# Counting the sources by lane on GpSimd in place of an identity product

## The chip, the cores and the metric

The kernel runs on one core of a Trainium2 chip. The engines of a core each work through a program of their own and wait for one another by semaphores: TensorE (PE in the profile, its weight loads PEld), VectorE (DVE), ScalarE (ACT), GpSimd (POOL) and SyncE (SP, which issues transfers). The metric is the device time of one execution in microseconds, as the median of several runs.

## The reference

Four graph layers run one after the other over 6250 nodes with 128 features and 100000 edges, each followed by a residual addition and a layer norm. The edges (`src`, `dst`) are the same in all four, and it is these alone that the change has to do with.

```
edge_index = jnp.stack([src, dst])
x = _layernorm(x + _L0_gnn_ref(x, edge_weight, ..., edge_index), axis=-1)          # GCN
x = _layernorm(x + _L1_gnn_ref(x, src, dst, ...), axis=-1)                          # GAT
x = _layernorm(x + _L2_gnn_ref(x, node_type_8, src, dst, edge_type_8, ...), axis=-1)  # HGT
x = _layernorm(x + _L3_gnn_ref(x, edge_index, ...), axis=-1)                        # gated messages, summed by src
```

Each layer gathers rows by one end of its edges and sums them by the other, for example in the first:

```
msg = norm[:, None] * h[src]
agg = jax.ops.segment_sum(msg, dst, num_segments=num_nodes)
```

## The kernel before

The 6250 nodes are 49 tiles of 128 (`NT` = 49, `P` = 128). So that each layer can sum by tile, the kernel first sorts the edges into chunks, once by destination and once by source. It does so on the chip, in three stages at its start: the edges are loaded and transposed (up to line 304), they are counted (lines 345 to 498), and each gets its place (up to line 745). The four layers follow and are most of the time.

The change is in the counting stage. The edges lie in `UC` = 784 columns of 128 lanes, and the stage takes 8 columns in a turn, `UG` = 98 turns. A node number is split into a tile number (`hi`, 0 to 48) and a place in the tile (`lo`, 0 to 127). In each turn VectorE makes three one-hot tables in bf16 with the helper `hots` (line 342 in the profile, whichever table it is): `s_hot`, 49x8 columns wide, for the tile of the source; `hi_hot`, 49x8, for the tile of the destination; `lo_hot`, 128x8, for the place of the destination. All three compare two operands in SBUF, the fixed row `iota_rep` and the keys of the turn's 8 columns.

TensorE then makes nine products. At line 470 it multiplies `s_hot` by the identity (`ident16`) and adds the result to `s_counts`, a PSUM bank of 392 columns; over the 98 turns that bank so becomes the count of edges by source tile and column place, for each lane apart. At line 472 eight products of 49 columns add up the count of destinations, `d_counts`. Products with `zeros` open and close the two sums (lines 463, 464, 475 and 476).

The tables lie in two buffers (`b` = 0 and 1). Two semaphores set the order: `nodes` counts the turns whose tables are ready, and `free` the turns whose products are done. VectorE may write the tables of turn n once the products of turn n - 2 are done. The helper `turns` writes turns 0 and 1 out and loops over the other 48 pairs. GpSimd has one iota in this stage (line 367) and is idle for the rest of it.

Behind the loop VectorE splits the edge weights into three parts and fills a buffer (lines 404 to 411), waits for `hist_done`, and then works out from the two counts where each tile's chunks begin (lines 414 to 452). `s_counts` is read there three times: summed at line 415, scanned at line 416, and subtracted at line 451.

The stage behind this one has the same three tables in each of its turns (line 342 again), while GpSimd issues scattered writes there (line 739). The layers' gathers are issued by GpSimd too (line 783), and in the layer norms GpSimd takes a power of seven columns (line 885).

Of the kernel before, what the change touches and what calls it, by code (L numbers as in the profile page):

```python
# [9 lines left out]
ALU = mybir.AluOpType  # L10
# [7 lines left out]
P = 128  # L18
NT = -(-N // P)
# [7 lines left out]
UG = UC // 8  # L27
# [37 lines left out]
def settle(eng):  # L65

    eng.nop(nofuse=True)


def turns(eng, count, body):  # L70

    body(0)
    with eng.Fori(1, count) as k:  # L73
        body(k)


def need(eng, sem, value):

    if not isinstance(value, int) or value > 0:
        eng.wait_ge(sem, value)  # L80
# [7 lines left out]
def bcast_mid(ap, n):  # L88
    return ap.unsqueeze(1).to_broadcast([ap.shape[0], n] + list(ap.shape[1:]))


def build(nc, t, out):
    ctx = ExitStack()
    with ctx:
# [5 lines left out]
        def sem(name):  # L100
            stage_sems.append(nc.alloc_semaphore(name))
            return stage_sems[-1]
# [55 lines left out]
        def bank(b, n=512, parts=P):  # L158
            return ps[0:parts, b * 512:b * 512 + n]
# [35 lines left out]
        e_in = {}  # L195
# [120 lines left out]
        def part(n, dt=F32):  # L316

            nonlocal sort_top
            if sort_top <= AT_Q < sort_top + n:
                sort_top = AT_BUF  # L320
            sort_top += n
            assert sort_top <= KEYS_AT, sort_top
            ap = arena[:, sort_top - n:sort_top]
            return ap if dt == F32 else ap.bitcast(dt)
# [3 lines left out]
        s_lo16, s_hi16 = (arena[:, AT_Q + PLACES * SC + i * SC // 2:AT_Q + PLACES * SC + (i + 1) * SC // 2].bitcast(BF16) for i in range(2))  # L328
# [4 lines left out]
        ident16 = part(P // 2, BF16)  # L333
        zeros = part(P)
# [5 lines left out]
        def hots(ap, keys, n, count):  # L340

            return nc.vector.tensor_tensor(ap, iota_rep[:, 0:count, :], bcast_mid(keys[:, bass.ds(8 * n, 8)], count), ALU.is_equal)
# [3 lines left out]
        lo_hot = part(8 * P, BF16).rearrange("p (b l i) -> p b l i", b=2, i=8)  # L346
        hi_hot = part(8 * NT, BF16).rearrange("p (b l i) -> p b l i", b=2, i=8)
        s_hot = part(8 * NT, BF16).rearrange("p (b l i) -> p b l i", b=2, i=8)
        w_rest = part(UC)
        hi_int = [part(UC).bitcast(I32) for _ in range(2)]  # L350
        fill = part(JC * 16 * 4)
# [7 lines left out]
        iota_ci = part(SC).bitcast(I32)  # L359
        split, filled, fill_set, iota_done, nodes, free, hist_done, base_v, base_p = (sem("h_" + n) for n in (  # L360
            "split", "filled", "fill_set", "iota_done", "nodes", "free", "done", "base_v", "base_p"))
        s_counts, d_counts = bank(0, 8 * NT), bank(1, NT)
        SIZED, PICKS = 3, 3
        with nc.Block() as block:
            @block.gpsimd
            def _(pool):
                nc.gpsimd.iota(iota_ci, [[1, SC]], base=0, channel_multiplier=0).then_inc(iota_done, 1)

            @block.sync
            def _(sp):  # L370
# [10 lines left out]
            def _(dve):  # L381
# [13 lines left out]
                def body(k):  # L395
                    for b in range(2):
                        n = 2 * k + b
                        need(dve, free, n - 1)
                        hots(s_hot[:, b], s_hi16, n, NT)
                        hots(hi_hot[:, b], d_hi16, n, NT)  # L400
                        hots(lo_hot[:, b], d_lo16, n, P).then_inc(nodes, 1)
                turns(dve, UG // 2, body)

                step(nc.vector.tensor_copy(w_part[:, 0], e_in["wgt"]))
# [5 lines left out]
                dve.wait_ge(iota_done, 1)  # L410
                step(nc.vector.tensor_copy(iota_c, iota_ci))
                dve.wait_ge(hist_done, 1)
                step = Chain(dve, base_v)
                step(nc.vector.tensor_copy(counts, d_counts))
                step(nc.vector.tensor_reduce(s_lanes, s_counts.rearrange("p (l i) -> p l i", i=8), AX.X, ALU.add))
# [38 lines left out]
            @block.tensor  # L454
            def _(pe):
                pe.wait_ge(split, 4)

                def tile_counts():
                    for j in range(2):
                        last = nc.tensor.matmul(ps[:, 2560 + j * 512:2560 + min(SC, (j + 1) * 512)], ones[0:NT, :],  # L460
                                                tile_ge[0:NT, j * 512:min(SC, (j + 1) * 512)], start=True, stop=True)
                    return last
                nc.tensor.matmul(s_counts, zeros[:, 0:P], e_in["src"][:, 0:8 * NT], start=True, stop=False, skip_group_check=True)
                nc.tensor.matmul(d_counts, zeros[:, 0:P], zeros[:, 0:NT], start=True, stop=False, skip_group_check=True)

                def body(k):
                    for b in range(2):
                        n = 2 * k + b
                        pe.wait_ge(nodes, n + 1)
                        nc.tensor.matmul(s_counts, ident16, s_hot[:, b].rearrange("p l i -> p (l i)"), start=False, stop=False, skip_group_check=True)  # L470
                        for i in range(8):
                            last = nc.tensor.matmul(d_counts, lo_hot[:, b, :, i], hi_hot[:, b, :, i], start=False, stop=False, skip_group_check=True)
                        last.then_inc(free, 1)
                turns(pe, UG // 2, body)
                nc.tensor.matmul(s_counts, zeros[:, 0:P], e_in["src"][:, 0:8 * NT], start=False, stop=True, skip_group_check=True)
                nc.tensor.matmul(d_counts, zeros[:, 0:P], zeros[:, 0:NT], start=False, stop=True, skip_group_check=True).then_inc(hist_done, 1)
                pe.wait_ge(base_v, 2)
                nc.tensor.matmul(bank(7, NT), ones[:, :], s_lanes, start=True, stop=True)
                nc.tensor.matmul(bank(1, NT), before[:, :], s_lanes, start=True, stop=True)
                nc.tensor.matmul(bank(2, NT), ones[:, :], counts, start=True, stop=True)  # L480
                nc.tensor.matmul(bank(3, NT), before[:, :], counts, start=True, stop=True).then_inc(base_p, 1)
                pe.wait_ge(base_v, SIZED + 4)
                nc.tensor.matmul(ps[0:NT, 2048:2049], size_row[0:1, :], ones[0:1, 0:1], start=True, stop=True)
                nc.tensor.matmul(ps[0:NT, 2049:2050], n_chunks[0:1, :], ones[0:1, 0:1], start=True, stop=True).then_inc(base_p, 1)
                pe.wait_ge(base_v, SIZED + 8)
                nc.tensor.matmul(ps[0:NT, 2050:2051], moved[0:NT, :], ones[0:NT, 0:1], start=True, stop=True)
                nc.tensor.matmul(ps[0:NT, 2051:2052], goes_before[0:NT, :], ones[0:NT, 0:1], start=True, stop=True)
                nc.tensor.matmul(ps[:, 2112:2112 + NT], ones[0:NT, :], moved[0:NT, :], start=True, stop=True).then_inc(base_p, 1)
                pe.wait_ge(base_v, SIZED + 14)
                nc.tensor.matmul(ps[:, 2176:2176 + NT], iota_part[0:NT, 0:1].to_broadcast([NT, P]), rank_hot, start=True, stop=True)  # L490
                tile_counts().then_inc(base_p, 1)
                pe.wait_ge(base_v, SIZED + 19)
                nc.tensor.matmul(ps[0:NT, 2049:2050], n_chunks[0:1, :], ones[0:1, 0:1], start=True, stop=True).then_inc(base_p, 1)
                pe.wait_ge(base_v, SIZED + 21)
                nc.tensor.matmul(ps[0:NT, 2050:2051], moved[0:NT, :], ones[0:NT, 0:1], start=True, stop=True)
                nc.tensor.matmul(ps[:, 2112:2112 + NT], ones[0:NT, :], moved[0:NT, :], start=True, stop=True).then_inc(base_p, 1)
                pe.wait_ge(base_v, SIZED + 25)
                tile_counts().then_inc(base_p, 1)
# [24 lines left out]
        begun, lo_hot, hot_c, hi_in, keyed, recs_in, hot_up, hot_T, hot_w, s_hot, s_picked, s_done, s_run, weighed, counted, run_set, found, ranked, picked, deg_done = (  # L523
            sem("d_" + n) for n in ("begun", "lo_hot", "hot_c", "hi_in", "keyed", "recs_in", "hot_up", "hot_T", "hot_w", "s_hot", "s_picked", "s_done", "s_run",
                                    "weighed", "counted", "run_set", "found", "ranked", "picked", "deg_done"))
# [2326 lines left out]
```

## Time and profile before

| what | value |
|---|---|
| median of 3 runs | 7801.36 us (7799.61 to 7806.23) |
| profiled execution, its own time | 7784.23 us |
| its span in the trace | 7782.4 us |
| granted TensorE clock, mean of the span | 0.764 |
| busy: PE, DVE, ACT, POOL | 65%, 60%, 42%, 63% |
| counting loop, first to last table | 45.72 to 178.56 us |
| TensorE's granted clock in it | 0.50 |

The span runs from the first instruction to the last that the profile shows. A busy share is a mean over stages that differ in what limits them; the counting loop is under 2% of the span and has to be read by itself. A row of the timeline gives the start, the length, the engine, the line, the operation with its output and inputs, and how many instructions of one kind it stands for (x6); in brackets how long the engine was idle before it, and what ended that. Starts and lengths of TensorE's products overlap, since they are pipelined.

### The profile page before, as it was taken

To read this page: it belongs to the slowest core of one execution; us is meant where nothing else is said; L and a number is where in the kernel's file an instruction comes from. 1 tells how busy PE (TensorE), PEld (TensorE's weight loads), DVE (VectorE), ACT (ScalarE), POOL (GpSimd) and SP (SyncE) were. 2 spreads that over 40 slices of the span, in tenths; PEclk is the share of its full clock that TensorE was granted. 3 is DMA by queue.
4 is the path that set the end of the run, shared out by engine and by line. 5 is a ranking of instruction groups with operands and counts; after the bars stand their busy time and mean duration, and the time that the engine had idled before them with its cause. 6 is when DMAs were issued, how large, how long until landed. Compare 5 with 4: busy or idle time off the path is not lost. (4 is left out here: it accounts for less than half of the span.)

```text
span 7782.4 us, 118192 instructions
## 1 busy us (share of the span) xinstructions
PE 5056.4 (65%) x26286; PEld 3797.9 (49%) x26287; DVE 4680.0 (60%) x12672; ACT 3285.9 (42%) x7820; POOL 4926.9 (63%) x4975
## 2 busy tenths in 40 slices
PE   6777775666665777772555547865666666677774
PEld 4555654444454555551444444435555543555553
DVE  7666664555555687774445545435666666566666
ACT  0222221444444455540444434435666641555553
POOL 0677775777776777774777770037777700777774
PEclk5665666888887888885666668977777777999887
DMA  0222221222223222233666672457777722666665
GB/s 27 59 53 54 55 53 47 54 55 55 54 55 47 53 55 55 55 53 89 181 180 178 182 164 83 146 169 220 231 226 227 218 74 77 210 201 200 202 202 139
DMA packets 818177, 921.29 MB, mean 118 GB/s; under 512 B 120930, under 2 KB 657002, under 8 KB 817706
## 3 DMA queue, kind: packets, MB, share of 16 engines
q0 software_dynamic: 198144, 441.54, 22.7%
q1 hardware_dynamic: 403498, 368.52, 16.0%
q10 hardware_dynamic: 216320, 109.07, 4.8%
q14 instruction: 166, 1.36, 0.1%
q8 instruction: 49, 0.80, 0.0%
HBM read 724.85 MB, written 193.87 MB: 118 GB/s over the span
## 5 line engine op out<-in xcount | busy, mean ns | idle before, releaser
L783 POOL DMA_INDIRECT arena<-t,stage_idx x3328 | 3266.1, 981 | 1249.3 <-issue 990.6
L822 PE MATMUL ps<-arena 128*128 128x128 f32 (+2 forms) x8320 | 1802.8, 378 | 767.0 <-DMA arena<-t,stage_idx 632.5
L822 PEld LDWEIGHTS ps<-arena 128*128 128x128 f32 x8320 | 1586.3, 258 | 1031.5 <-issue 929.4
L831 DVE TENSOR_TENSOR arena<-arena,ps 128x512 f32 (+2 forms) x1040 | 835.5, 803 | 731.1 <-PE ps L822 661.0
L739 POOL DMA_INDIRECT d_rec<-arena x784 | 782.1, 998 | 441.5 <-issue 244.8
L2664 POOL DMA_INDIRECT arena<-t,stage_idx x832 | 828.9, 996 | 297.0 <-issue 224.8
L819 PE MATMUL ps<-int_tmp 128*128 128x512 bf16 (+1 forms) x1664 | 555.9, 402 | 627.4 <-DVE arena L831 345.7
L1861 PE MATMUL ps<-arena 128*128 x2496 | 390.5, 293 | 581.4 <-DVE arena L2087 326.0
L1263 PE MATMUL ps<-arena 128*128 128x416 f16 x3328 | 718.1, 367 | 0.0
L1195 ACT ACTIVATE arena<-arena 128x128 f16<-128x128 f16 x1664 | 662.3, 480 | 7.1
L1861 PEld LDWEIGHTS ps<-arena 128*128 128x128 f32 (+1 forms) x2496 | 343.8, 203 | 638.9 <-issue 617.4
L819 PEld LDWEIGHTS ps<-int_tmp 128*128 128x128 bf16 x1664 | 152.6, 112 | 751.2 <-DVE arena L831 417.0
L1766 ACT ACTIVATE arena<-iota_row,stage_lw 128x128 f32<-128x128 f32 x1664 | 508.8, 388 | 6.9
L1220 DVE TENSOR_SCALAR arena<-iota_row,stage_lw 128x128 f32<-128x128 f32 x1664 | 474.7, 365 | 55.4 <-DVE stage_lw L1212 51.1
L700 PE MATMUL ps<-arena 128*128 128x49 f32 x1568 | 322.4, 386 | 249.4 <-DVE arena L591 249.2
L885 POOL TENSOR_TENSOR small<-small,neg_half 128x7 f32<-128x7 f32 x21 | 31.1, 1482 | 713.0 <-DVEq L870 713.0
L700 PEld LDWEIGHTS ps<-arena 128*128 128x128 f32 x1568 | 312.6, 304 | 292.6 <-issue 221.3
L2697 ACT ACTIVATE arena<-iota_row,small 128x128 f32<-128x128 f32 x832 | 254.6, 389 | 452.7 <-PE ps L822 452.4
L1263 PEld LDWEIGHTS ps<-arena 128*128 128x128 f16 x3328 | 317.1, 108 | 217.3 <-issue 58.7
L2761 DVE TENSOR_TENSOR arena<-ps,arena 128x512 f32<-128x512 f32 x208 | 143.8, 691 | 435.4 <-DMA arena<-t,stage_idx 388.6
L2107 DVE TENSOR_TENSOR arena<-ps,arena 128x512 f32<-128x512 f32 x208 | 135.7, 687 | 308.5 <-DMA arena<-t,stage_idx 266.6
L1231 DVE TENSOR_SCALAR arena<-arena 128x832 f16<-128x832 f16 x832 | 313.8, 438 | 0.0
(445 smaller groups left out, 8259.1 us busy)
## 6 DMA issues: line engine op xcount, KB each, us to landing
spill<-arena ACTq DMA_DIRECT2D x208, 512.0 KB
arena<-spill SPq DMA_DIRECT2D x208, 512.0 KB, 5.2
arena<-t,stage_idx POOLq DMA_INDIRECT x4160, 3.4
arena<-d_loT SPq DMA_DIRECT2D x208, 256.0 KB, 4.6
arena<-s_loT SPq DMA_DIRECT2D x104, 512.0 KB, 4.8
arena<-key_d SPq DMA_DIRECT2D x98, 512.0 KB
t<-arena SPq DMA_DIRECT2D x98, 512.0 KB, 3.0
d_rec<-arena POOLq DMA_INDIRECT x784
```

What stands on the lines that cost most here:

```text
L700: last = nc.tensor.matmul(pick_bank(b)[:, i * NT:(i + 1) * NT], at_loT[:, b, i * EC:(i + 1) * EC], run, start=True, stop=True)
L739: pool.indirect_dma_start(out=d_rec[:, :], out_offset=bass.IndirectOffsetOnAxis(ap=row[:, 8 * b + i:8 * b + i + 1], axis=0), in_=recs_st[: ...
L783: pool.indirect_dma_start(out=rows[r][:, i, :], out_offset=None, in_=table, in_offset=bass.IndirectOffsetOnAxis(ap=stage_idx[:, 8 * r + i: ...
L819: nc.tensor.matmul(half[:, :, 0:self.width], zeros16[:, 0:P], self.blank, start=True, stop=False, skip_group_check=True)
L822: return nc.tensor.matmul(self.banks[i // 4][:, bass.ds(self.slot[i], self.width)], weights, rows, start=False, stop=False, skip_group_che ...
L831: nc.vector.tensor_tensor(at, at, got, ALU.add).then_inc(self.added, 1)
L1195: last = nc.scalar.activation(at_r[:, b, a, j], far[:, b, j], ACT.Relu, bias=place_st[:, b, 2 + 2 * a, j:j + 1], scale=place_st[:, b, 3 + ...
L1220: one_hot = nc.vector.tensor_scalar(at[:, s, :], iota_row[:, :], lw_st[:, s, 0:1], lw_st[:, s, 1:2], ALU.is_equal, ALU.mult)
L1263: nc.tensor.matmul(place_bank(a, z), at_r[:, b, a, j], at_q[:, b, j, z * Q_W:(z + 1) * Q_W], start=False, stop=False, skip_group_check=True)
L1766: last = nc.scalar.activation(at[:, b, i], iota_row[:, :], ACT.Abs, bias=minus_lo[:, 8 * b + i:8 * b + i + 1])
L1861: last = nc.tensor.matmul(looked_up(b, z)[:, (i - 4 * z) * tab_w:(i - 4 * z + 1) * tab_w], hot_T[:, b, i * P:(i + 1) * P], source[:, bass. ...
L2664: pool.indirect_dma_start(out=rows[:, i, :], out_offset=None, in_=t4, in_offset=bass.IndirectOffsetOnAxis(ap=stage_idx[:, i:i + 1], axis=0 ...
```

## The change

GpSimd keeps `s_counts` in SBUF and adds `s_hot` to it in each turn. Semaphore `s_ones` counts the `s_hot` tables that are ready, `s_added` the additions that are done (and the memset ahead of them). VectorE makes `s_hot` first in a turn; it waits for the addition of turn n - 2 ahead of it, and for `free` only ahead of `hi_hot`. Both waits are put on an instruction of their own (`settle`). TensorE's identity product and the zero products for `s_counts` are gone.

```
--- before.py
+++ after.py
@@ -346,6 +346,7 @@
+        s_counts = part(8 * NT)
...
-        s_counts, d_counts = bank(0, 8 * NT), bank(1, NT)
+        d_counts = bank(1, NT)
+        s_ones, s_added = sem("h_s_ones"), sem("h_s_added")
...
             @block.gpsimd
             def _(pool):
                 nc.gpsimd.iota(iota_ci, [[1, SC]], base=0, channel_multiplier=0).then_inc(iota_done, 1)
+                nc.gpsimd.memset(s_counts, 0.0).then_inc(s_added, 1)
+
+                def body(k):
+                    for b in range(2):
+                        n = 2 * k + b
+                        pool.wait_ge(s_ones, n + 1)
+                        pool.wait_ge(s_added, n + 1)
+                        nc.gpsimd.tensor_tensor(s_counts, s_counts, s_hot[:, b].rearrange("p l i -> p (l i)"), ALU.add).then_inc(s_added, 1)
+                turns(pool, UG // 2, body)
...
                 def body(k):
                     for b in range(2):
                         n = 2 * k + b
+                        need(dve, s_added, n)
+                        settle(nc.vector)
+                        hots(s_hot[:, b], s_hi16, n, NT).then_inc(s_ones, 1)
                         need(dve, free, n - 1)
-                        hots(s_hot[:, b], s_hi16, n, NT)
+                        settle(nc.vector)
                         hots(hi_hot[:, b], d_hi16, n, NT)
                         hots(lo_hot[:, b], d_lo16, n, P).then_inc(nodes, 1)
                 turns(dve, UG // 2, body)
...
                 dve.wait_ge(hist_done, 1)
+                dve.wait_ge(s_added, UG + 1)
...
-                nc.tensor.matmul(s_counts, zeros[:, 0:P], e_in["src"][:, 0:8 * NT], start=True, stop=False, skip_group_check=True)
                 nc.tensor.matmul(d_counts, zeros[:, 0:P], zeros[:, 0:NT], start=True, stop=False, skip_group_check=True)
...
                         pe.wait_ge(nodes, n + 1)
-                        nc.tensor.matmul(s_counts, ident16, s_hot[:, b].rearrange("p l i -> p (l i)"), start=False, stop=False, skip_group_check=True)
                         for i in range(8):
                             last = nc.tensor.matmul(d_counts, lo_hot[:, b, :, i], hi_hot[:, b, :, i], start=False, stop=False, skip_group_check=True)
                         last.then_inc(free, 1)
                 turns(pe, UG // 2, body)
-                nc.tensor.matmul(s_counts, zeros[:, 0:P], e_in["src"][:, 0:8 * NT], start=False, stop=True, skip_group_check=True)
```

On VectorE, the last turn of the counting loop and the loop's end, as it stood. `L342` is `hots`; a row `ISA` is an instruction that only waits or sets registers. The list names a semaphore by the first name that its number had, and `edge_f` is here what the code calls `free`.

```order
L342 ISA [waits edge_f]
L342 TENSOR_TENSOR arena<-arena 128x392
L342 ISA
L342 TENSOR_TENSOR arena<-arena 128x392
L342 ISA
L342 TENSOR_TENSOR arena<-arena 128x1024
L73 REGISTER_ALU
L73 COMPARE_AND_BRANCH
```

The same turn now:

```order
L342 ISA [waits h_s_added]
L342 TENSOR_TENSOR arena<-arena 128x392
L342 ISA [waits edge_f]
L342 TENSOR_TENSOR arena<-arena 128x392
L342 ISA
L342 TENSOR_TENSOR arena<-arena 128x1024
L73 REGISTER_ALU
L73 COMPARE_AND_BRANCH
```

The wait for TensorE has moved behind the first table, and a wait for GpSimd stands ahead of that one.

On TensorE, the loop over pairs of turns, as it stood (line 470 is the identity product, line 472 the eight for the destinations; line 73 is the loop itself):

```order
L470 MATMUL ps<-arena 128x392
L472 MATMUL ps<-arena 128x49 x8
L469 REGISTER_ALU
L470 MATMUL ps<-arena 128x392
L472 MATMUL ps<-arena 128x49 x8
L73 REGISTER_ALU
L73 COMPARE_AND_BRANCH
```

And on GpSimd, where the stage had only the iota of its first row, what it has now (line 377 is the addition, with two turns ahead of the loop and two in it):

```order
L369 IOTA arena 128x832
L370 MEMSET arena 128x392
L377 TENSOR_TENSOR arena<-arena 128x392 [waits h_s_added,h_s_ones] x2
L73 UNCONDITIONAL_BRANCH
L73 ISA
L377 TENSOR_TENSOR arena<-arena 128x392 [waits h_s_added,h_s_ones]
L375 REGISTER_ALU
L377 TENSOR_TENSOR arena<-arena 128x392 [waits h_s_added,h_s_ones]
L73 REGISTER_ALU
L73 COMPARE_AND_BRANCH
```

TensorE's loop keeps only its rows of eight products, and one addition on GpSimd stands for each row of line 470.

## Rows read from the trace of the kernel before

**Rows 1.** The page: its head and the busy time of each engine.

```profile
span 7782.4 us, 118192 instructions
...
PE 5056.4 (65%) x26286; PEld 3797.9 (49%) x26287; DVE 4680.0 (60%) x12672; ACT 3285.9 (42%) x7820; POOL 4926.9 (63%) x4975
```

**Rows 2.** Timeline, VectorE where the counting loop begins (start, length in us).

```profile
45.72 2.39 DVE L342 TENSOR_TENSOR arena<-arena 128x392 bf16<-128x392 bf16 x6
```

**Rows 3.** Timeline, one pair of turns late in the loop, and its end.

```profile
171.90 2.39 DVE L342 TENSOR_TENSOR arena<-arena 128x392 bf16<-128x392 bf16 x6 [0.32 <-PE ps L472]
...
173.20 0.51 PE L470 MATMUL ps<-arena 128*128 128x392 bf16 x1 [0.33 <-DVE arena L342]
...
173.50 0.93 PE L472 MATMUL ps<-arena 128*128 128x49 bf16 x8
...
174.61 2.39 DVE L342 TENSOR_TENSOR arena<-arena 128x392 bf16<-128x392 bf16 x6 [0.33 <-PE ps L472]
...
177.32 1.24 DVE L342 TENSOR_TENSOR arena<-arena 128x392 bf16<-128x392 bf16 x3 [0.33 <-PE ps L472]
...
178.48 0.56 DVE L404 CAST arena<-arena 128x784 bf16<-128x784 f32 x1
...
187.28 0.58 DVE L411 CAST arena<-arena 128x832 f32<-128x832 int32 x1
```

**Rows 4.** Windows, the counting loop: busy us of each engine, then PEclk.

```profile
45.70:178.00 132.30, 117.10 (x872) 85.16 (x873) 118.29 (x294) 0.00 (x0) 0.00 (x0) 0.50 0.00 0
```

**Rows 5.** Groups by form, 45 to 185 us: busy us, mean ns, idle.

```profile
L342 DVE TENSOR_TENSOR arena<-arena 128x1024 bf16<-128x1024 bf16 x98 | 67.2, 686 | 0.0
L342 DVE TENSOR_TENSOR arena<-arena 128x392 bf16<-128x392 bf16 x196 | 62.2, 360 | 14.0 <-PE ps L472 12.5
```

**Rows 6.** Timeline, VectorE and GpSimd in the stage behind the counting.

```profile
629.80 1.23 DVE L342 TENSOR_TENSOR arena<-arena 128x392 bf16<-128x392 bf16 x3
...
630.42 1.16 POOL L739 DMA_INDIRECT d_rec<-arena  x1 [0.30 <-issue]
630.95 0.77 DVE L603 TENSOR_TENSOR arena<-arena 128x1176 bf16<-128x1176 bf16 x1
```

**Rows 7.** Timeline, VectorE at the end of the counting stage.

```profile
211.30 0.56 DVE L451 TENSOR_TENSOR arena<-arena,ps 128x392 f32<-128x392 f32 x1
211.90 0.57 DVE L452 TENSOR_TENSOR arena<-arena 128x392 f32<-128x392 f32 x1
```

**Rows 8.** Groups by form, GpSimd, whole span.

```profile
L885 POOL TENSOR_TENSOR small<-small,neg_half 128x7 f32<-128x7 f32 x21 | 31.1, 1482 | 713.0 <-DVEq L870 713.0
...
L2239 POOL TENSOR_TENSOR inv<-inv,neg_half 128x49 f32<-128x49 f32 x1 | 8.2, 8227 | 96.0 <-POOLq L107 96.0
...
L367 POOL IOTA arena<- 128x832 int32 x1 | 0.8, 822 | 36.2 <-POOLq L107 36.2
L255 POOL IOTA int_tmp<- 128x128 int32 x1 | 0.2, 229 | 0.4 <-ACTq L214 0.4
```

**Rows 9.** Timeline, VectorE's copies and GpSimd's gathers in the first layer.

```profile
1355.74 0.17 DVE L769 COPY stage_idx<-d_src 128x8 int32<-128x8 int32 x1
...
1364.49 0.94 POOL L783 DMA_INDIRECT arena<-t,stage_idx  x1 [0.30 <-PE ps L822]
1365.03 0.40 DVE L769 COPY stage_idx<-d_src 128x8 int32<-128x8 int32 x1
...
1384.90 0.94 POOL L783 DMA_INDIRECT arena<-t,stage_idx  x1 [0.30 <-PE ps L822]
1385.53 0.31 DVE L769 COPY stage_idx<-d_src 128x8 int32 x1
```

**Rows 10.** Timeline, VectorE and GpSimd in the last layer norm.

```profile
7741.20 1.48 POOL L885 TENSOR_TENSOR small<-small,neg_half 128x7 f32<-128x7 f32 x1 [5.42 <-DVEq L870]
7741.28 1.09 DVE L2796 TENSOR_TENSOR arena<-arena 128x896 f32<-128x896 f32 x1 [0.21 <-DVE small L869]
7742.40 1.09 DVE L2797 TENSOR_TENSOR arena<-arena 128x896 f32<-128x896 f32 x1
```

## The prediction

> **What bounds the kernel now.** I read the page first: the span is 7782.4 us, and no engine is busy for more than 65% of it [rows 1], so what the change is worth is read from the stretch that it edits. That stretch is the counting loop of 98 turns, which the timeline shows from its first comparison at 45.72 us [rows 2] to the end of its last one, 177.32 + 1.24 = 178.56 us [rows 3]: 132.84 us, or 1.355 us a turn, 1.7% of the span. The windows view of it has VectorE busy for 118.29 of 132.30 us, TensorE for 117.10, GpSimd not at all, and TensorE at a granted clock of 0.50, its 1.2 GHz level [rows 4]. Neither engine alone explains 1.355 us, and the timeline says why. VectorE makes six one-hot tables (two turns) in 2.39 us [rows 2], and late in the loop still the same six, idling 0.32 us for TensorE ahead of them [rows 3]. The view that groups instructions by form has the sum: VectorE idled 14.0 us ahead of its 392-column tables, 12.5 us of it for line 472 [rows 5]. The ring is this one: a turn on VectorE (half of 2.39 us, 1.20 us), 0.10 us to TensorE, TensorE's nine products from 173.20 to 174.43 us (1.23 us), 0.18 us back to VectorE at 174.61 us; 2.71 us from 171.90 us for two turns, because the tables lie in two buffers [rows 3].
>
> **What the change removes.** One of TensorE's nine products in each turn, the 128x392 one at line 470. Its record is 0.51 us long, but the first of the eight others starts 0.30 us behind it [rows 3], so TensorE's turn falls from 1.23 to 0.93 us. The table of sources no longer waits for TensorE either. The ring is then hi and lo tables (0.360 + 0.686 us alone [rows 5], about 0.96 us with their overlap), 0.10 us, 0.93 us and 0.18 us: 2.17 us for two turns. That is under two turns of VectorE, so the ring is no longer the limit and VectorE's own work is. The trace has a turn of the same three tables in the next stage, with one separate wait between them: 1.23 us [rows 6]. So 98 x 1.23 = 120.5 us, and the loop would win 12.3 us, if GpSimd cost nothing. The zero products ahead of and behind the loop (lines 463 and 475) win nothing: VectorE works on from 178.48 to 187.28 + 0.58 = 187.86 us beside the latter [rows 3]. The counts then come from SBUF in place of PSUM; the two 128x392 subtractions and additions at lines 451 and 452, one with PSUM and one without, took 0.56 and 0.57 us [rows 7], so that is nothing either.
>
> **What it adds.** 98 additions on GpSimd, 128x392, f32 plus bf16, and one memset, which lies beside VectorE's first 8 us of the stage. No GpSimd addition stands in the trace. The nearest rows are its iotas: 229 ns for 128 columns and 822 ns for 832 [rows 8], so 0.842 ns a column over a fixed 121 ns; at 392 columns that is 0.45 us for one stream of written columns, the lower end. The powers are the other end: 1482 ns for 7 columns and 8227 ns for 49 [rows 8], 161 ns a column, 63 us at 392, which is the price of a power and not of an addition (98 of them would take 6.2 ms). I go by the iota, the row it is nearer to, with two streams (0.78 us) to three (1.11 us: two read, one written), and take 0.95 us. The Trainium skill ("GPSIMD Engine Reference", section 3.1) gives 4497 ns for an addition of 2048 f32 columns; as an estimate in proportion 0.86 us here, by which the sum below would be about 9 us smaller.
>
> The addition also waits for the addition before it, and its successor on GpSimd is only the next addition, so nothing else is queued behind that wait. Between two GpSimd instructions the trace has 0.30 us of issue [rows 6]. Alone, GpSimd would need 0.95 + 0.30 = 1.25 us a turn, beside VectorE's 1.23: an even race, with two turns of slack from the two buffers.
>
> **The step on which the sign hangs** is whether the two engines can work at once. Rows that say they hold each other up: a copy of 128x8 on VectorE takes 0.17 us at 1355.74 us, but the one at 1365.03 us takes 0.40 us and ends at 1365.43 us, with the GpSimd instruction of 1364.49 us; the one at 1385.53 us takes 0.31 us and ends at 1385.84 us, again together with GpSimd's [rows 9]. The other way round, GpSimd's issue of a transfer, 0.94 us in rows 9, takes 1.16 us beside a 128x1176 product of VectorE [rows 6]. Rows that say they don't: in the last stage a VectorE product of two 128x896 operands, both in SBUF, takes 1.09 us both beside a GpSimd power of 1.48 us and behind it [rows 10], but that power reads only 7 columns; and the three tables of rows 6 keep their 1.23 us beside a GpSimd instruction that moves next to no columns. All three tables read two operands from SBUF, and VectorE is to make them without a pause, so here GpSimd streams 392 columns twice against an engine that is always reading. The Trainium skill ("SBUF — State Buffer", section "Who interferes with whom") says that a VectorE instruction with two SBUF inputs and a GpSimd instruction that reads SBUF exclude one another for the whole instruction; the 1.09 us of rows 10 don't bear out "whole", while the copies that end with GpSimd's instruction do. By the rule a turn is the sum of both engines' work, as priced next; without it 1.23 us.
>
> I forecast that they take turns. A turn is then 1.23 us of VectorE plus 0.95 us of GpSimd, plus the overlap lost where GpSimd cuts in (the tables take 2 x 0.360 + 0.686 = 1.41 us apart and 1.23 us together, two joints, 0.09 us each): 2.27 us. TensorE's 2.17 us for two turns hides under it. (2.27 - 1.355) x 98 = +90 us. Behind the loop VectorE waits for the last addition, which hides under its 9.3 us of work up to 187.86 us [rows 3]. The profiled execution took 7784.23 us, 1.8 us more than its span; the median of the runs is 7801.36 us, 17 us above it, and I put the difference on the median: 7801 + 90 = 7891 us. With 0.78 and 1.11 us for the addition the turn is 2.10 and 2.43 us, +73 and +105 us: 7874 to 7907 us for this case.
>
> **Rivals.** First, no exclusion and a GpSimd that keeps up: the ring opens and VectorE sets 1.23 to 1.26 us a turn, -12 to -9 us, 7789 to 7792 us. For it: rows 10. Against it: the copies of rows 9.
>
> Second, no exclusion, but GpSimd is the bound: its addition with two streams, three or a little more, 0.30 us of issue and the wait for its own last addition (a semaphore between engines costs 0.10 to 0.18 us here) give 0.78 + 0.30 = 1.08 us up to 1.11 + 0.30 + 0.18 = 1.59 us. It decides from 1.355 us on; at its end it costs 0.235 x 98 = 23 us, and if mixing bf16 with f32 adds a fourth stream (1.44 + 0.48 = 1.92 us) 55 us: 7802 to 7856 us. That is slower by another way, with VectorE idle for GpSimd and no comparison stretched.
>
> Third, the overlap is partial: only the columns that GpSimd reads (one stream, 0.33 us) are taken from VectorE, so 1.23 + 0.33 = 1.56 us, +20 us, 7821 us.
>
> That the change doesn't do what it says can be left out: the order shows the product gone and 98 additions in its place.
>
> **How the numbers follow.** Taking turns 0.55, with a longer stall than I price in a small part of it; no exclusion and GpSimd level 0.26; GpSimd as bound 0.11; partial 0.08. What a measurement of this kernel can tell from no change is 0.2%, 15.6 us. The first rival gives -12 us, inside it; 0.05 of its 0.26 is for a win of over 15.6 us, for which VectorE's own 118.29 us of tables in 132.84 us leave hardly any room. Of GpSimd as bound 0.05 and of the partial case 0.03 are inside 15.6 us. So faster 0.05, same 0.21 + 0.05 + 0.03 = 0.29, slower 0.66. The range has to hold the first rival as well as the forecast: 7787 to 7912 us, the likeliest case's own being 7874 to 7907 us.
>
> **What the profile will show.** If I am right: the counting loop grows from 132.8 to about 222 us; GpSimd has 98 additions near 0.95 us, or longer records that contain its waiting; VectorE's tables are longer than 0.360 and 0.686 us or are parted by waits for line 377, about one addition each turn; TensorE idles more, at 0.50 still. If the tables keep 0.36 and 0.69 us and VectorE has no waits in the loop, exclusion is wrong and the first rival holds; if they keep their lengths and VectorE idles for GpSimd, the second. The forecast is wrong above all if a GpSimd addition reads in short bursts between VectorE's reads.

## The result: slower by half of what was forecast

The changed kernel took 7848.9 us (median of 8 runs, 7841.47 to 7856.53), against 7800.79 us for the kernel before in 8 runs beside it. The ratio is 1.0061, with a 95% interval of 1.005 to 1.0072: about 48 us slower. The forecast was 7891 us, 90 us slower, in a range of 7787 to 7912 us. The sign and the taking of turns came out as forecast, the size is little more than half of it. The time is below the 7874 to 7907 us of the case that I held likeliest; it lies in the range only because that had to reach down to the first rival as well.

The page of the changed kernel, head and busy times, answers to [rows 1]:

```profile
span 7839.3 us, 118668 instructions
...
PE 5028.2 (64%) x26184; PEld 3784.5 (48%) x26185; DVE 4748.7 (61%) x12672; ACT 3285.4 (42%) x7820; POOL 5034.8 (64%) x5074
```

TensorE lost 28 us of busy time, VectorE gained 69 us with the same number of instructions, and GpSimd gained 99 instructions. The windows view of the changed counting loop, columns as in [rows 4] (length, then busy us of PE, PEld, DVE, ACT, POOL, then the granted clock):

```profile
46.40:226.20 179.80, 92.04 (x776) 71.48 (x776) 179.73 (x295) 0.00 (x0) 91.31 (x98) 0.50 0.00 0
```

The loop takes 179.8 us in place of 132.84, 47 us more, which is the loss. VectorE is busy in all of it, so hardly any gap is left between its instructions; they have become longer. Which ones, the groups by form say (mean ns behind the busy time, then the idle time ahead of them):

```profile
L342 DVE TENSOR_TENSOR arena<-arena 128x1024 bf16<-128x1024 bf16 x98 | 133.8, 1365 | 0.0
...
L377 POOL TENSOR_TENSOR arena<-arena 128x392 f32<-128x392 f32 x98 | 91.3, 932 | 94.6 <-DVE arena L342 94.6
...
L342 DVE TENSOR_TENSOR arena<-arena 128x392 bf16<-128x392 bf16 x196 | 61.1, 351 | 0.1
```

Against [rows 5] the wide table (the places of the destinations) went from 686 to 1365 ns, while the two narrow ones stayed at 351. The timeline of one turn shows why it is the wide one (first the addition and the wide table, then the two narrow tables of the next turn, then the next addition):

```profile
98.25 0.93 POOL L377 TENSOR_TENSOR arena<-arena 128x392 f32<-128x392 f32 x1 [0.90 <-DVE arena L342]
98.36 1.36 DVE L342 TENSOR_TENSOR arena<-arena 128x1024 bf16<-128x1024 bf16 x1
...
99.65 0.63 DVE L342 TENSOR_TENSOR arena<-arena 128x392 bf16<-128x392 bf16 x2
...
100.08 0.93 POOL L377 TENSOR_TENSOR arena<-arena 128x392 f32<-128x392 f32 x1 [0.90 <-DVE arena L342]
```

The addition starts once the table of sources is there, just ahead of the wide table. It ends at 99.18 us, and the wide table 0.54 us behind it, at 99.72 us. The addition's own record is 0.93 us in every turn. One turn is 1.83 us.

The profiled executions differ by more than the loop does, 56.9 us against 47. The rest is spread over the later stages, where GpSimd's 3328 gather issues took 984 ns each in place of 981; the medians, 48 us apart, leave hardly any room for it, and I can't say whether it is more than chance.

### The profile page after: what moved, and what is told of

Read it like the earlier page. It is cut to its first block and busy times, and to the rows that moved or that the text cites. A ratio compares the mean times of both kernels' runs of the same rounds, so it can differ in the third digit from the quotient of the medians.

```text
span 7839.3 us, 118668 instructions
## 1 busy us (share of the span) xinstructions
PE 5028.2 (64%) x26184; PEld 3784.5 (48%) x26185; DVE 4748.7 (61%) x12672; ACT 3285.4 (42%) x7820; POOL 5034.8 (64%) x5074
```

## The experiments

**The order of the waits alone.** The theory was that all of the loss is the addition's, and that the order of the waits by itself is a gain. This kernel keeps the identity product on TensorE and takes the order over:

```
-                        need(dve, free, n - 1)
-                        hots(s_hot[:, b], s_hi16, n, NT)
+                        need(dve, s_added, n - 1)
+                        settle(nc.vector)
+                        hots(s_hot[:, b], s_hi16, n, NT).then_inc(s_ones, 1)
+                        need(dve, free, n - 1)
+                        settle(nc.vector)
                         hots(hi_hot[:, b], d_hi16, n, NT)
...
-                        pe.wait_ge(nodes, n + 1)
-                        nc.tensor.matmul(s_counts, ident16, ..., start=False, stop=False, skip_group_check=True)
+                        pe.wait_ge(s_ones, n + 1)
+                        nc.tensor.matmul(s_counts, ident16, ..., start=False, stop=False, skip_group_check=True).then_inc(s_added, 1)
+                        pe.wait_ge(nodes, n + 1)
```

> The identity product stays on TensorE, but VectorE makes the table of sources first and waits for TensorE's eight products only ahead of the second table, and TensorE makes the identity product as soon as that first table is there. GpSimd does nothing in the loop. Theory (the loss comes from GpSimd's additions alone, the new order by itself is a gain): the loop goes from 132.8 us to about 120.5 us, 1.23 us a turn, and the kernel to about 7789 us, 12 us below the kernel before. Rival (the new order of the waits costs something itself, or the ring was not what held VectorE): 1.355 us a turn or more, 7801 us or above.

It took 7767.72 us against 7789.56 us beside it, a ratio of 0.9974 (0.9965 to 0.9984): faster than the kernel before, by 22 us where 12 were expected. Its counting loop in the windows view:

```profile
46.40:159.30 112.90, 111.97 (x874) 78.87 (x874) 112.71 (x295) 0.00 (x0) 0.00 (x0) 0.50 0.00 0
```

VectorE is busy for 112.71 of 112.90 us, 1.152 us a turn. TensorE is nearly as busy, 111.97 us, but its weight loads for the eight products wait for VectorE once in each of the 98 turns, 33.7 us in all, so VectorE sets the pace. So the ring was what held VectorE, and with it open VectorE's own floor is lower than the 1.23 us that I had read from a single turn in [rows 6]: without a gap between turns, the last table of one overlaps with the first of the next too. The rows of the kernel before held this number already: six tables in a row take 2.39 us and three take 1.24 us [rows 3], so a second turn right behind the first costs 1.15 us.

**Half of that order.** Here TensorE makes the identity product where the kernel before has it, behind all three tables (it waits for `nodes` in place of `s_ones`), and only VectorE's wait has moved.

> Half of the opened ring: VectorE makes the table of sources first and waits for the eight products only ahead of the second table, but TensorE makes the identity product where the kernel before has it, behind all three tables. Theory (the ring of two tables, a whole turn of TensorE and two semaphores sets the pace, 0.96 + 0.10 + 1.23 + 0.18 = 2.47 us for two turns): about 1.23 us a turn, 12 us below the kernel before. Rival (the wait at the head of the turn was the whole loss): 1.15 us a turn and 20 us below, as with the whole ring.

It took 7791.44 us against 7799.76 us, a ratio of 0.9989 (0.9981 to 0.9998). In the timeline the ring is still closed:

```profile
100.35 2.38 DVE L342 TENSOR_TENSOR arena<-arena 128x392 bf16<-128x392 bf16 x6 [0.19 <-issue]
...
101.37 0.51 PE L474 MATMUL ps<-arena 128*128 128x392 bf16 x1 [0.19 <-DVE arena L342]
...
101.67 0.94 PE L476 MATMUL ps<-arena 128*128 128x49 bf16 x8
...
102.93 2.38 DVE L342 TENSOR_TENSOR arena<-arena 128x392 bf16<-128x392 bf16 x6 [0.20 <-issue]
```

Each row of six begins here with the second table of a turn, the one that waits for the eight products. TensorE's first product follows 1.02 us behind it, the eight end at 102.61 us, and the next row of six starts 0.32 us later, where my sum had 0.18 us. The row books the 0.20 us of idle time ahead of it as issue, so the wait for TensorE is read from this order and not from the row. Two turns take 2.58 us, 1.29 us each, between 2.71 us before and the 2.30 us of the open ring; my sum of the ring said 2.47 us. Of the 0.20 us a turn that the open ring wins, 0.07 us come with VectorE's wait and the rest with taking the identity product out of the ring; in the kernel's time that is about 8 us (2 to 15 by the interval) of 22.

**The addition beside the open ring.** To the kernel with the open ring this one adds GpSimd's additions, into a scratch sum that nobody reads, with the wait of VectorE on them. TensorE does all of its old work.

```
+                        pool.wait_ge(s_ones, n + 1)
+                        pool.wait_ge(s_beside, n + 1)
+                        nc.gpsimd.tensor_tensor(s_extra, s_extra, s_hot[:, b].rearrange("p l i -> p (l i)"), ALU.add).then_inc(s_beside, 1)
...
+                        need(dve, s_beside, n)
```

> As the kernel with the opened ring, and GpSimd adds the table of sources to a scratch sum of its own as in the changed kernel; nothing reads that sum. Theory (VectorE's tables and GpSimd's addition exclude one another): 1.83 us a turn as in the changed kernel, the 1024-column table 1.36 us, the 392-column ones 0.35 us. Rival (the stretch comes of TensorE's different work, not of GpSimd): 1.23 us a turn, 0.69 us for the wide table.

```profile
L342 DVE TENSOR_TENSOR arena<-arena 128x1024 bf16<-128x1024 bf16 x93 | 126.9, 1364 | 0.0
...
L377 POOL TENSOR_TENSOR arena<-arena 128x392 f32<-128x392 f32 x93 | 86.6, 931 | 90.1 <-DVE arena L342 90.1
```

These groups by form are those of the changed kernel to a nanosecond, and the kernel's time of 7844.47 us (one run) lies among the changed kernel's runs. The addition alone makes the stretch. The next five kernels change only that instruction in this kernel, and the last two change a table or the order of the tables in the changed kernel. Each has one run, and 17 runs of the kernel before already lay between 7786.97 and 7812.66 us, so it is the lengths and the turns in their traces that are compared.

**A GpSimd instruction that only writes.** `nc.gpsimd.memset(s_extra, 0.0)` in place of the addition, first with 392 columns, then with 980, so that it lasts as long as the addition.

> As the kernel before it, but GpSimd sets the 392 columns of its scratch to zero in place of adding to them, an instruction of about 0.97 us that reads nothing. Theory (what excludes is GpSimd reading): the wide table is back at 0.69 us, 1.23 to 1.3 us a turn. Rival (any GpSimd instruction of this length holds VectorE up): the wide table 1.36 us or more, 1.83 us a turn or more.

> As the kernel in which GpSimd sets 392 scratch columns to zero (0.43 us each), with 980 columns, so that an instruction that only writes lasts as long as the addition, about 0.93 us. Theory (only reading excludes): the wide table 0.68 us, 1.15 us a turn. Rival (the shorter zeroing was harmless because it was short): the wide table ends 0.5 us behind the zeroing, 1.36 us, and a turn takes 1.83 us.

```profile
L378 POOL MEMSET arena<- 128x980 f32 x71 | 65.4, 921 | 16.1 <-DVE arena L342 16.1
...
L342 DVE TENSOR_TENSOR arena<-arena 128x1024 bf16<-128x1024 bf16 x70 | 47.8, 682 | 0.0
L342 DVE TENSOR_TENSOR arena<-arena 128x392 bf16<-128x392 bf16 x140 | 43.9, 354 | 0.0
```

The narrow memset took 430 ns, not 0.97 us, and the kernel 7764.83 us. That left its length open as an excuse, which the wide one closes: in these groups of its loop GpSimd writes for 0.92 us of every 1.15 us, and the wide table stays at 682 ns (7766.27 us). A GpSimd instruction that only writes does not hold this table up.

**A GpSimd instruction that reads little.** A power of four columns, `nc.gpsimd.tensor_tensor(s_extra[:, 0:4], ones[:, 0:4], neg_half[:, 0:4], ALU.pow)`.

> GpSimd takes a power of 4 columns in each turn, about 1.0 us by the slope of the powers, which reads 4 columns twice at its start. Theory A (exclusion lasts as long as GpSimd still has to read): the wide table 0.69 to 0.75 us, 1.23 to 1.3 us a turn. Theory B (a GpSimd instruction that reads at all excludes for its whole length): the wide table about 1.4 us, about 1.9 us a turn.

```profile
L377 POOL TENSOR_TENSOR arena<-ones,neg_half 128x4 f32<-128x4 f32 x98 | 99.1, 1011 | 21.1 <-DVE arena L342 7.2
...
L342 DVE TENSOR_TENSOR arena<-arena 128x1024 bf16<-128x1024 bf16 x101 | 69.0, 683 | 0.0
```

A GpSimd instruction of 1.01 us, longer than the addition, with two operands in SBUF, and the wide table is untouched at 683 ns (7774.07 us). So the exclusion does not last as long as the instruction. This one has only eight columns to read, which fits an exclusion that lasts while GpSimd still reads; when it reads them, the trace does not show.

**Half an addition, and a copy.** The addition with 196 columns in place of 392, and `nc.gpsimd.tensor_copy(s_extra, ...)`, which reads the table of sources alone.

> As the kernel in which GpSimd adds to a scratch sum (1.83 us a turn), with half of the columns, 196 of 392. Theory (the wide table gets to read only when the addition has read its last columns, and then ends 0.5 us behind it): the addition about 0.5 us, the wide table about 0.95 us, 1.41 us a turn. Rival (each addition costs a fixed hand-over, whatever its width): the wide table 1.36 us, 1.83 us a turn.

> As the kernel in which GpSimd adds to a scratch sum, but GpSimd copies the table of sources to the scratch: one operand is read, not two. Theory (reading excludes, one operand is enough): the wide table ends about 0.5 us behind the copy, so with a copy of 0.45 to 0.6 us it takes 0.9 to 1.05 us and a turn 1.35 to 1.5 us. Rival (only two operands at once exclude): 0.69 us, 1.15 us a turn.

The timelines of the two, first the half addition:

```profile
100.14 0.58 POOL L377 TENSOR_TENSOR arena<-arena 128x196 f32<-128x196 f32 x1 [0.90 <-DVE arena L342]
100.25 1.02 DVE L342 TENSOR_TENSOR arena<-arena 128x1024 bf16<-128x1024 bf16 x1
```

```profile
99.37 0.52 POOL L378 CAST arena<-arena 128x392 f32<-128x392 bf16 x1 [0.97 <-DVE arena L342]
99.41 1.02 DVE L342 TENSOR_TENSOR arena<-arena 128x1024 bf16<-128x1024 bf16 x1
```

The half addition takes 0.58 us (0.5 expected), and the wide table ends 0.55 us behind it; the copy takes 0.52 us, and the wide table ends 0.54 us behind it. Both read 392 columns, half of the 784 that the whole addition reads, and both stretch the wide table by 0.34 us, half of 0.68 us. So the stretch follows how much GpSimd reads, with no fixed hand-over, and one operand is enough. Turns of 1.48 and 1.49 us follow, the first 0.07 us over what was expected, since the half addition is 0.08 us longer, and the second within it. The kernels took 7800.26 and 7817.74 us; with turns so alike, the 17 us between these two runs don't come of the loop.

**One SBUF input less on VectorE.** The changed kernel, with the row that the wide table compares with read from PSUM:

```
+        iota_ps = ps[:, 1024:2048].rearrange("p (l i) -> p l i", i=8)
...
-                        hots(lo_hot[:, b], d_lo16, n, P).then_inc(nodes, 1)
+                        nc.vector.tensor_tensor(lo_hot[:, b], iota_ps, bcast_mid(d_lo16[:, bass.ds(8 * n, 8)], P), ALU.is_equal).then_inc(nodes, 1)
```

> The changed kernel, with the row of lane numbers that the wide table compares with read from PSUM (in f32) in place of SBUF, so that this one table has a single SBUF input. Theory (what excludes is VectorE's second SBUF input): the wide table takes about 1.2 us, which is its own time from PSUM without GpSimd, none of it waiting, and a turn about 1.7 us. Rival (GpSimd's reading holds up every VectorE instruction that reads SBUF): about 1.9 us for the wide table and about 2.4 us a turn.

```profile
99.25 0.93 POOL L378 TENSOR_TENSOR arena<-arena 128x392 f32<-128x392 f32 x1 [0.74 <-DVE arena L342]
99.36 1.22 DVE L417 TENSOR_TENSOR arena<-ps,arena 128x1024 bf16<-128x1024 f32 x1
```

Beside the same addition the table takes 1.22 us, and a turn 1.67 us. That is the time of 1024 columns from PSUM with no wait in it: in the kernel before, the 208 additions of that width at line 831, with one input in PSUM and one in SBUF and no GpSimd addition beside them, took 1210 ns each. The 0.68 us on top, which the rival asked for, are not there. VectorE still reads its keys from SBUF, so it is the second SBUF input that GpSimd's reading shuts out. One thing is not parted from that: the row in PSUM is in f32, which makes the table slower as well, and a slower table with both inputs in SBUF was not run. The turn is 0.16 us shorter than the changed kernel's (7835.48 us), but the table from PSUM is slower than the same table from SBUF alone (0.68 us), so the turn stays above the 1.355 us of the kernel before.

**The wide table first.** The changed kernel with the order sources, places, destination tiles:

```
-                        hots(hi_hot[:, b], d_hi16, n, NT)
-                        hots(lo_hot[:, b], d_lo16, n, P).then_inc(nodes, 1)
+                        hots(lo_hot[:, b], d_lo16, n, P)
+                        hots(hi_hot[:, b], d_hi16, n, NT).then_inc(nodes, 1)
```

> The changed kernel with the wide table made second and the table of destination tiles third. Theory (whichever of the two engines starts to read first keeps the other out): the wide table, which begins ahead of the addition, stays at 0.69 us, the addition's record grows from 0.93 to about 1.3 us or its start moves back, the third table grows from 0.35 to about 1.1 us, and a turn takes about 2.0 us. Rival (the two share by columns, in proportion): the wide table is stretched again, and the turn stays at 1.83 us.

```profile
99.33 1.26 POOL L377 TENSOR_TENSOR arena<-arena 128x392 f32<-128x392 f32 x1 [0.57 <-DVE arena L342]
99.78 1.04 DVE L342 TENSOR_TENSOR arena<-arena 128x392 bf16<-128x392 bf16 x1
...
101.17 1.26 POOL L377 TENSOR_TENSOR arena<-arena 128x392 f32<-128x392 f32 x1 [0.57 <-DVE arena L342]
```

Now the addition is the one that waits: its record grows from 0.93 to 1.26 us, the wide table (679 ns in the groups by form) is left alone, and the narrow table behind it grows from 0.35 to 1.04 us and ends 0.23 us behind the addition. All three lengths are as the theory said. The turn is not: 1.84 us, where I expected 2.0 and the rival 1.83 (7843.25 us). Who starts first keeps the other out, but the order only decides who waits; the reading of both, one behind the other, is the same sum. The kernel with the copy has both cases in one run: in its first turn the two records start 0.02 us apart, not 0.04 us (47.27 and 47.29 us), and there the wide table keeps its 0.68 us and the copy takes 1.08 us in place of 0.52. The start of a record alone does not say which of the two reads first.

## Why the forecast held in kind and missed in size

**The ring (held).** I said that the loop is a ring of a VectorE turn, a TensorE turn and two semaphores, that the identity product's 0.30 us and the moved wait open it, and that VectorE is then the bound. The kernel with the open ring shows it.

**VectorE's floor (mis-sized).** 1.23 us a turn, from one turn in [rows 6], is 1.152 us in a loop without gaps. The gain that the addition spoils was therefore 20 us of loop, not 12.3. For the same reason VectorE's 118.29 busy us, which I took to leave hardly any room for a win of over 15.6 us, were no floor: in the open ring they are 112.71 us.

**The addition (held).** 0.95 us was taken, 0.932 us measured. GpSimd idles 0.90 us a turn for VectorE, so it never was the bound, and the second rival is out. No run has the addition without VectorE's tables beside it, so whether its 0.93 us hold a little waiting too stays open.

**Taking turns (held in kind).** The first rival is out, as the wide table shows. The third, in which only the columns that GpSimd reads are taken from VectorE, had a price that fits: 0.33 us a stream, against 0.34 us for the copy, which reads one, and 0.68 us for the addition, which reads two. I had counted one stream; with two and the floor of 1.152 us it would have given 1.81 us a turn, and with one its 7821 us were still nearer than the forecast. The stretches alone don't part it from taking turns. What does is the kernel with the wide table first: there the wide table loses nothing (679 ns) and the addition waits for it, so a table that is under way gives up no columns. The doubt of [rows 10] had the right answer in it: the power there reads so little that there is next to nothing to exclude, and the experiment with four columns shows the same. The copies of [rows 9], on which I leaned for the sign, read one SBUF input beside a gather's issue; no run tested them, so that they pointed the right way may be luck. By the Trainium skill ("SBUF — State Buffer", section "Who interferes with whom") the two exclude one another, and each waits for the one that started first: the wide table shows it one way, the kernel with the wide table first the other. Its "whole instruction" is not what the run with the power shows (683 ns beside a power of 1011 ns).

**The sum of a turn (mis-sized).** I added the whole addition to the whole of VectorE's turn, and 0.09 us of lost overlap: 1.23 + 0.95 + 0.09 = 2.27 us. What was measured is 1.152 + 0.68 = 1.83 us, where 0.68 is the stretch of the wide table alone (1365 - 683 ns). Of the addition's 0.93 us, 0.11 pass before the wide table would have begun, while VectorE finishes the narrow one (98.25 and 98.36 us in the timeline). Another 0.14 us hide under the wide table's own start-up: its record is 0.68 us long when alone, but it needs only 0.54 us once it may read. 0.93 - 0.11 - 0.14 = 0.68 us. I had priced the joint as a loss, and it is a saving. The 0.14 us recur in the kernels with the half addition and the copy, whose tables end 0.55 and 0.54 us behind GpSimd. That each instruction has a head that needs no reading, and that these heads lie under the other's reading, is how I explain the two times; the rows don't show what the engines do in them. Of the error of 0.44 us a turn, 0.08 is VectorE's floor, 0.02 the addition, 0.09 the overlap that wasn't lost, and 0.25 the two hidden heads. Over 98 turns that is 43 us; the forecast was 42 us too high.

**What hides (held).** The last addition ends at 224.73 + 0.93 = 225.66 us, ahead of the end of VectorE's last table; nothing waits for it behind the loop. TensorE's granted clock stayed at 0.50, and its longer idle time cost nothing.

## What to carry to other kernels

Work moved to an idle engine is not free because that engine is idle: here it read SBUF while the busy engine read two inputs from SBUF, and they took turns. The gain lay in the order of the waits, not in the engine that did the sum: taken alone, the order is 0.26% faster, and the addition turns that into a loss of 0.6%. When two engines must take turns, price the overlap at each hand-over from rows where the two meet, and take a loop's floor from back-to-back rows rather than from one isolated turn.

## What the runs showed of the hardware

- GpSimd's addition of f32 and bf16 took 932 ns at 392 columns and 584 ns at 196: 1.78 ns a column over 0.24 us. Its memset took 430 ns at 392 and 921 ns at 980, and its copy from bf16 to f32 518 ns at 392.
- VectorE's comparisons of two SBUF operands, 128x1024 in bf16, lose nothing beside a GpSimd memset of 921 ns (682 ns) or a power of four columns (683 ns), and 0.68 us beside an addition of 932 ns.
- The changed kernel's one memset at the head of the stage took 0.97 us, against 430 ns for the same shape inside the loop. It started as the iota ahead of it on GpSimd ended, ran beside VectorE's cast, and ended 0.36 us behind that:

```profile
38.01 0.82 POOL L369 IOTA arena<- 128x832 int32 x1 [36.86 <-POOLq L107]
...
38.30 1.08 DVE L395 CAST arena<-iota_row 128x1024 bf16<-128x1024 f32 x1
38.77 0.97 POOL L370 MEMSET arena<- 128x392 f32 x1
```

Whether VectorE's cast holds it up, though it only writes, or the iota ahead of it does, was not tested.
